# Three-layer GNN with GRU cells: first and last instructions rearranged, two groups' first layer taken up sooner, and one node state turned by VectorE and DRAM instead of TensorE

## The diff under test

It has three parts.

The sequence of items from index 36 on. Before: (3,10), (1,14), (2,12), (3,11), (1,15), (2,13), (3,12), (2,14), (2,15), then (3,13) to (3,15). After: (1,14), (3,10), (1,15), (2,12), (3,11), (2,13), (2,14), (3,12), (2,15), then (3,13) to (3,15). Work that prepares the first layer of groups 14 and 15 is placed by a fixed number of steps ahead of it, and so moves one and two steps forward with it; the flip of group 15's first nodes is three steps ahead in place of four.

The state (1,15) joins the bounced ones: a VectorE block transpose and DRAM in place of eight TensorE transposes and a VectorE copy.

The ends. At the start, gate constants are formed after the first low parts, the low weights of gate n come before the low part of u, ScalarE forms the high nodes of group 3 ahead of a state's high part, and VectorE forms group 4's mean and variance and group 5's first statistics at the end of step 3. In the last item, VectorE alone forms `kept` in full width into the free PSUM bank ps_turn, adds x, and makes the fresh part in full width in PSUM; only the result is made in two halves. Before, GpSimd made one half of `kept`, VectorE the other, and tanh, x and the fresh part went by halves.

```diff
 ORDER = ([(1, 0), (1, 1), (1, 2), (2, 0), (1, 3), (2, 1), (3, 0)]
-         + [i for g in range(4, GROUPS) for i in ((1, g), (2, g - 2), (3, g - 3))]
-         + [(2, GROUPS - 2), (2, GROUPS - 1)] + [(3, g) for g in range(GROUPS - 3, GROUPS)])
+         + [i for g in range(4, GROUPS - 2) for i in ((1, g), (2, g - 2), (3, g - 3))][:-1]
+         + [(1, GROUPS - 2), (3, GROUPS - 6), (1, GROUPS - 1), (2, GROUPS - 4), (3, GROUPS - 5), (2, GROUPS - 3),
+            (2, GROUPS - 2), (3, GROUPS - 4), (2, GROUPS - 1)] + [(3, g) for g in range(GROUPS - 3, GROUPS)])
...
-BOUNCED_STATES = [(1, g) for g in range(4, GROUPS - 1)]
+BOUNCED_STATES = [(1, g) for g in range(4, GROUPS)]
...
-FLIP = ({(0, g): 7 if g == 5 else AT[1, g] - 4 for g in BOUNCED_FIRST}
+FLIP = ({(0, g): 7 if g == 5 else AT[1, g] - (3 if g == GROUPS - 1 else 4) for g in BOUNCED_FIRST}
...
-                for cols in [slice(0, N)] if n < ITEMS - 1 else [half_of(0), half_of(1)]:
-                    to = bank if n < ITEMS - 1 else r_sb
-                    act.activation(to[:, cols], bank[:, cols], ACT.Tanh,
+                to = bank if n < ITEMS - 1 else ps_r[(n - 1) % 2]
+                act.activation(to[:, :], bank[:, :], ACT.Tanh,
...
                     if NORM_A[g] < m and g == 3:
                         normalise(g, (2, 3))
+                        nodes0_hi(g)
...
+                dve.tensor_tensor(ps_turn[:, :], z_sb[:, n % 2, :], state[:, LAYERS - 1, g % SLOTS, :],
+                                  ALU.mult).then_inc(s_kept, 1)
...
+                dve.scalar_tensor_tensor(out=kept[:, (ITEMS - 1) % 2, :], in0=ps_turn[:, :], scalar=1.0 / H_SCALE,
+                                         in1=x_turned[:, g % SLOTS, :], op0=ALU.mult, op1=ALU.add).then_inc(s_with_x, 1)
...
+                t = ps_r[(n - 1) % 2][:, :]
+                dve.wait_ge(s_tanh, n + 1)
+                dve.scalar_tensor_tensor(out=t, in0=z_sb[:, n % 2, :], scalar=1.0, in1=t,
                                          op0=ALU.subtract, op1=ALU.mult).then_inc(s_fresh, 1)
...
+                if m == 0:
+                    weights_lo(NN)
                 if it is not None:
                     u_lo(it)
-                if m == 0:
-                    weights_lo(NN)
...
                     if NODES0_LO[3] == m:
                         nodes0_lo(3)
-                    if g in TURNED_FIRST:
+                    elif g in TURNED_FIRST:
                         mean_and_variance(g)
...
+                if NODES0_LO[3] == m:
+                    for g in at_step(STATS_B, m):
+                        mean_and_variance(g)
+                    first_statistics(m)
...
-            gate_constants()
             nodes0_lo(0)
             first_parts0_lo()
+            gate_constants()
...
-                if b1 is not None:
+                if b1 is not None and b1 != ORDER[-1]:
                     kept_part(b1)
```

More of the change, by code:

```diff
@@ L183, in build @@
             sem("s_bias"))
-        s_top, s_kept_last = sem("s_top"), sem("s_kept_last")
+        s_top = sem("s_top")
         s_prod, s_rows, s_wturn, s_whi, s_wlo = (
@@ L574, in gate_n @@
                 bank = ps_n[n % 2]
-                for cols in [slice(0, N)] if n < ITEMS - 1 else [half_of(0), half_of(1)]:
-                    to = bank if n < ITEMS - 1 else r_sb
-                    act.activation(to[:, cols], bank[:, cols], ACT.Tanh,
-                                   bias=bias_ih[:, NN:NN + 1], scale=back_scale[:, NN:NN + 1]).then_inc(s_tanh, 1)
+                to = bank if n < ITEMS - 1 else ps_r[(n - 1) % 2]
+                act.activation(to[:, :], bank[:, :], ACT.Tanh,
+                               bias=bias_ih[:, NN:NN + 1], scale=back_scale[:, NN:NN + 1]).then_inc(s_tanh, 1)
             def u_hi(it):
@@ L620, in step @@
                 for g in at_step(NODES0_HI, m):
-                    nodes0_hi(g)
+                    if g != 3:
+                        nodes0_hi(g)
                 if b1 is not None:
@@ L778, in last_kept, with last_with_x, last_fresh @@
                 g = GROUPS - 1
-                cols = half_of(1)
                 dve.wait_ge(s_z, n + 1)
-                dve.tensor_tensor(kept[:, n % 2, cols], z_sb[:, n % 2, cols], state[:, LAYERS - 1, g % SLOTS, cols],
-                                  ALU.mult).then_inc(s_kept_last, 1)
-            def last_with_x(half):
-                n = ITEMS - 1
[L786 to L801, removed]
+                dve.tensor_tensor(ps_turn[:, :], z_sb[:, n % 2, :], state[:, LAYERS - 1, g % SLOTS, :],
+                                  ALU.mult).then_inc(s_kept, 1)
+            def last_with_x():
+                g = GROUPS - 1
+                dve.wait_ge(s_kept, ITEMS)
+                dve.wait_ge(s_xt[g % SLOTS], (g // SLOTS + 1) * 16)
+                dve.scalar_tensor_tensor(out=kept[:, (ITEMS - 1) % 2, :], in0=ps_turn[:, :], scalar=1.0 / H_SCALE,
+                                         in1=x_turned[:, g % SLOTS, :], op0=ALU.mult, op1=ALU.add).then_inc(s_with_x, 1)
+            def last_fresh():
+                n = ITEMS - 1
+                t = ps_r[(n - 1) % 2][:, :]
+                dve.wait_ge(s_tanh, n + 1)
+                dve.scalar_tensor_tensor(out=t, in0=z_sb[:, n % 2, :], scalar=1.0, in1=t,
                                          op0=ALU.subtract, op1=ALU.mult).then_inc(s_fresh, 1)
@@ L807, in last_result @@
                 cols = half_of(half)
-                dve.wait_ge(s_fresh, n + 1 + half)
-                dve.wait_ge(s_with_x, g + 2)
+                dve.wait_ge(s_fresh, n + 1)
+                dve.wait_ge(s_with_x, g + 1)
                 dve.wait_ge(s_store[g % SLOTS], g // SLOTS * 16)
-                dve.tensor_tensor(result[:, g % SLOTS, cols], kept[:, n % 2, cols], r_sb[:, cols],
+                dve.tensor_tensor(result[:, g % SLOTS, cols], kept[:, n % 2, cols], ps_r[(n - 1) % 2][:, cols],
                                   ALU.subtract).then_inc(s_state, 1)
@@ L841, in flip, with first_statistics @@
                               src.rearrange("p (a s i) -> p i a s", i=GPG, s=Q)).then_inc(s_flip, 1)
+            def first_statistics(m):
+                for g in at_step(STATS_A, m):
+                    if STATS_B[g] > m:
+                        norm_stats(g, range(2))
             def step(m, back):
@@ L864, in step @@
                         nodes0_lo(3)
-                    if g in TURNED_FIRST:
+                    elif g in TURNED_FIRST:
                         mean_and_variance(g)
-                for g in at_step(STATS_A, m):
-                    if STATS_B[g] > m:
-                        norm_stats(g, range(2))
+                if NODES0_LO[3] != m:
+                    first_statistics(m)
                 for g in at_step(ADJACENCY, m):
@@ L883, in step @@
                     last_kept()
-                    last_with_x(1)
-                    last_with_x(0)
+                    last_with_x()
                 elif b1 is not None and b1[0] == LAYERS:
@@ L891, in step @@
                 if b1 == ORDER[-1]:
+                    last_fresh()
                     for half in range(2):
-                        last_fresh(half)
                         last_result(half)
@@ L980, in kept_part @@
                 wait_before(pool, s_state, n - 1)
-                cols = slice(0, N) if it != ORDER[-1] else half_of(0)
-                pool.tensor_tensor(kept[:, n % 2, cols], z_sb[:, n % 2, cols], state[:, layer - 1, g % SLOTS, cols],
+                pool.tensor_tensor(kept[:, n % 2, :], z_sb[:, n % 2, :], state[:, layer - 1, g % SLOTS, :],
                                    ALU.mult).then_inc(s_kept, 1)
```

## The program it belongs to

```python
h = jnp.maximum(_layernorm(x), 0.0)
A = (adj != 0).astype(x.dtype)
for i in range(3):
    m = jnp.einsum('bnd,de->bne', h, weight[i])
    aggr = jnp.einsum('bst,bsd->btd', A, m)
    gi, gh = aggr @ w_ih.T + b_ih, h @ w_hh.T + b_hh   # each split into r, z, n
    r, z = sigmoid(i_r + h_r), sigmoid(i_z + h_z)
    n = jnp.tanh(i_n + r * h_n)
    h = (1.0 - z) * n + z * h
return x + h
```

## Where the time went without the edit

| | before |
|---|---|
| median of three runs | 243.34 us |
| the profiled execution: its time / its span | 242.84 us / 241.0 us |
| PE busy | 230.8 us (96%) |
| DVE busy | 201.9 us (84%) |
| ACT busy | 194.1 us (81%) |
| POOL busy | 160.8 us (67%) |
| granted TensorE clock, mean | 0.998 |

### One profiled run, no edit

How to read it: one execution, slowest core, us unless ns; L and a number is a source line. 1 busy time by engine, 2 the same in 40 slices (tenths; PEclk the granted TensorE clock), 3 DMA queues, 4 the chain that set the end, 5 groups by cost and what they waited for, 6 DMA issues and landing times. The chain is left out here.

```text
span 241.0 us, 4679 instructions
## 1 busy us (share of the span) xinstructions
PE 230.8 (96%) x1487; PEld 120.7 (50%) x1487; DVE 201.9 (84%) x425; ACT 194.1 (81%) x328; POOL 160.8 (67%) x173
## 2 busy tenths in 40 slices
PE   7799989999999999999999999999999999999981
PEld 3445545554454555454454555454554555554530
DVE  2999998888989989797979899797969678585786
ACT  2698888999899898889899898889876776776662
POOL 1857778797977958686868869676648265344521
PEclk9999999999999999999999999999999999999999
DMA  6945230206776655466557456545456643301012
GB/s 227 337 150 166 93 132 3 88 6 157 232 130 199 103 178 113 91 198 107 155 90 212 72 156 153 149 100 80 131 87 174 90 131 43 133 3 44 3 45 87
DMA packets 64936, 29.21 MB, mean 121 GB/s; under 512 B 47888, under 2 KB 53904, under 8 KB 64912
## 3 DMA queue, kind: packets, MB, share of 16 engines
q1 hardware_dynamic: 64624, 28.32, 46.7%
q10 hardware_dynamic: 288, 0.59, 0.8%
HBM read 18.94 MB, written 9.96 MB: 120 GB/s over the span
## 5 line engine op out<-in xcount | busy, mean ns | idle before, releaser
L982 POOL TENSOR_TENSOR kept<-z_sb,state 128x512 f32<-128x512 f32 (+1 forms) x48 | 60.7, 1265 | 58.0 <-ACT z_sb L561 50.6
L578 ACT ACTIVATE ps_n<-ps_n,w_hid_sb,back_scale 128x512 f32<-128x512 f32 x47 | 35.2, 750 | 31.2 <-PE ps_n L454 31.1
L756 DVE SCALAR_TENSOR_TENSOR ps_n<-z_sb,ps_n 128x512 f32<-128x512 f32 x47 | 32.3, 688 | 25.5 <-ACT ps_n L578 25.4
L561 ACT ACTIVATE z_sb<-ps_z,gate_bias,back_scale 128x512 f32<-128x512 f32 x48 | 37.3, 778 | 1.4 <-PE ps_z L360 1.4
L988 POOL TENSOR_TENSOR parts<-state,parts 128x512 f16<-128x512 f32 x32 | 37.3, 1166 | 1.4 <-ACT parts L590 1.4
L568 ACT ACTIVATE r_sb<-ps_r,gate_bias,back_scale 128x512 f32<-128x512 f32 x48 | 37.0, 772 | 0.2 <-PE ps_r L360 0.2
L749 DVE SCALAR_TENSOR_TENSOR ps_n<-ps_n,bhn_scaled,r_sb 128x512 f32<-128x512 f32 x48 | 36.0, 750 | 0.0
L742 DVE SCALAR_TENSOR_TENSOR u<-ps_u,u 128x512 f16<-128x512 f32 x48 | 32.6, 679 | 0.1
L543 ACT ACTIVATE normed<-x_all,shift,inv_std 128x128 f32<-128x128 f32 x64 | 27.8, 501 | 4.9 <-POOL shift L959 4.9
L584 ACT ACTIVATE u<-ps_u 128x512 f16<-128x512 f32 x48 | 28.9, 602 | 1.9 <-PE ps_u L401 1.8
L400 PE MATMUL ps_u<-adj_one,nodes 128*128 128x128 f16 x192 | 26.6, 219 | 0.0
(11 more groups left out here) (113 smaller groups left out, 540.6 us busy)
## 6 DMA issues: line engine op xcount, KB each, us to landing
bounce<-flipped SPq DMA_DIRECT2D x88, 64.0 KB, 2.9
x_all<-in_x_n SPq DMA_DIRECT2D x16, 256.0 KB, 3.6
adj_int<-in_adj SPq DMA_DIRECT2D x16, 256.0 KB, 4.0
x_turned<-in_x_f SPq DMA_DIRECT2D x16, 256.0 KB, 3.5
out_h<-result SPq DMA_DIRECT2D x15, 256.0 KB, 3.1
parts<-bounce SPq DMA_DIRECT2D x11, 256.0 KB, 2.8
nodes<-bounce SPq DMA_DIRECT2D x11, 256.0 KB, 2.8
w_in_sb<-in_w_in ACTq DMA_DIRECT2D x1, 384.0 KB, 4.2
```

What stands on the lines that cost most here:

```text
L561: act.activation(z_sb[:, n % 2, :], ps_z[n % 2][:, :], ACT.Sigmoid, bias=gate_bias[:, Z:Z + 1], scale=back_scale[:, Z:Z + 1]).then_inc(s_z, 1)
L578: act.activation(to[:, cols], bank[:, cols], ACT.Tanh, bias=bias_ih[:, NN:NN + 1], scale=back_scale[:, NN:NN + 1]).then_inc(s_tanh, 1)
L756: dve.scalar_tensor_tensor(out=ps_n[n % 2][:, :], in0=z_sb[:, n % 2, :], scalar=1.0, in1=ps_n[n % 2][:, :], op0=ALU.subtract, op1=ALU.mult ...
L982: pool.tensor_tensor(kept[:, n % 2, cols], z_sb[:, n % 2, cols], state[:, layer - 1, g % SLOTS, cols], ALU.mult).then_inc(s_kept, 1)
```

## Forecast, written ahead of the run

The prediction took TensorE to bound the kernel from about 40 to 230 us. Its terms, 0.45 + 0.1 + 0.4 + 0.1 - 0.1 = 0.95 us saved, gave 242.4 us, range 241.7 to 243.1 us.

## On the chip

Change in run time: +0.37%.

| | before | after |
|---|---|---|
| median, six runs each | 243.36 us | 244.39 us |
| range of the six runs | 243.31 to 243.76 us | 244.14 to 244.52 us |
| the profiled execution: time / span | 242.84 / 241.0 us | 244.14 / 242.3 us |
| PE busy | 230.8 us | 231.2 us |
| DVE busy | 201.9 us | 206.2 us |

The ratio is 1.0037 (95% interval 1.0027 to 1.0048): the kernel became slower by about 0.9 us, and the medians are 1.03 us apart.

What follows compares the result with a forecast made beforehand.

Steps and rivals of the forecast that it cites:

- a turn less: State (1,15) leaves TensorE for DRAM: the next matmul's start moves from 202.35 to 201.90, so 0.45 us go.
- TensorE bounds the kernel: From about 40 to 230 us TensorE shows no idle time, at full granted clock; work taken from it counts in full.
- The state (2,14) gets a step more: In the new sequence, state (2,14) has one more step before its use, worth perhaps 0.1 us.
- Start: Group 3's transposes waited 0.61 us for VectorE; high nodes formed sooner and statistics moved behind give 0.4 us back.
- The swaps before step 1: Before step 1, swaps only trade places on a VectorE without a gap: 0 within 0.1 us.
- Allowance of 0.1 us for the denser preparation of groups 14 and 15: Three groups' work packed into seven steps in place of nine: 0.1 us allowed for delays of TensorE.
- The strongest way to a slower kernel: Steps 28 to 38: VectorE or ScalarE half a microsecond late in several, TensorE waiting each time; 244.1 us, slower 0.06.
- End: Last item on VectorE, in full width with two result halves, ends near 238.7 in place of 238.81: 0.1 us less.

## Review

### Why the prediction was wrong

The prediction was 242.4 us (241.7 to 243.1), 0.95 us faster; the kernel took 244.39 us against 243.36, ratio 1.0037.

**Main cause.** TensorE, which sets the time, got new waits for engines whose work the change had only moved. A step here is the time from TensorE's first aggregation matmul of one item to that of the next. Waits for GpSimd made step 5 longer by 1.10 us, waits for VectorE the steps 29 and 32 by 0.45 and 0.38 us, and 0.28 us of waiting for GpSimd came ahead of step 0. They outweigh the gains, 0.45 us for a turn less and 0.76 us in step 3. The new sequence of items with the state through DRAM, put alone into the old kernel, made it 0.27% slower (0.14% to 0.41%). With group 4's variance and the gate constants put back where they were, the changed kernel's loss fell from 0.37% to 0.12%; with group 15's second statistics and group 13's adjacency moved a step later as well, it was gone (ratio 0.9997, 0.9986 to 1.0007).

**TensorE bounds the kernel, and a turn less is 0.45 us: right.** Step 41, where the turn of (1,15) was, is 4.33 us in place of 4.78, and TensorE has no wait for the DRAM path.

**The state (2,14) gets a step more, worth 0.1 us: over-sized, it was 0.03.** Steps 45 and 46 together are 10.20 us in place of 10.23. TensorE had no wait there to win back: step 45 fell from 5.42 to 4.78 us and step 46 rose from 4.81 to 5.42 only because three matmuls of a reset gate, which had stood ahead of one aggregation, now stand behind it.

**Start, 0.4 us back from the early high nodes and the statistics moved behind: wrong, the steps 3 to 8 lost 0.3 us.** Step 3 even gained 0.76 us, most of it since VectorE's subtraction no longer met GpSimd's low state: I had taken its 1.23 us as given, and it is 0.69 without that meeting. But I followed the moved work only to the engine that was relieved, and not to those who wait for it. The variance, 1.57 us later, feeds a power on GpSimd (the variance to the minus one half) of 1.02 us, behind which stand `kept` (z times the old state) and the low part of the state in program order, and TensorE's transposes waited 1.10 us for a low state two steps on. With the variance alone put back, the kernel took 243.88 us, and steps 1 to 46 were 0.36 us shorter. It isn't 1.1, because the early high nodes have a price of their own: they put GpSimd's low state beside VectorE's mean, which then took 1.14 us in place of 0.17. Step 5 got 0.73 us back and step 4 lost 0.34.

**The swaps before step 1 only trade places, 0 within 0.1 us: wrong.** VectorE had no gap, but the swap changed which of its operations run beside which of GpSimd's. The second of three GpSimd operations that scale weight rows took 1.11 us in place of 0.61 beside VectorE's low nodes, and TensorE waited 0.28 us for it. From the first statistics to the first aggregation it is 7.50 and 7.51 us in the two traces with the gate constants moved, and 7.00 to 7.24 us in the six with them in their old place, so the swap costs 0.26 to 0.51 us by the traces. How much of it counts in the time is uncertain: the two pairs of kernels that differ only in it are 0.01% and 0.12% apart.

**Allowance of 0.1 us for the denser preparation of groups 14 and 15: mis-sized, it was 0.83 us.** This and the start missed by about 0.7 us each. I had counted busy time over a stretch, where it just fits. The strongest way to a slower kernel that I named, VectorE or ScalarE late in the steps 28 to 38 and 244.1 us, is what happened in its kind, through VectorE and in two steps, the 29 and 32; that its 244.1 us lies near the result is luck, as the rest of the loss came from the start. No wait for ScalarE is in it: the result, which frees TensorE's PSUM bank, is the last of a chain, and in step 31 an adjacency of 0.40 us took 1.38 beside a GpSimd operation. With group 15's statistics and group 13's adjacency moved a step later in the kernel with only the new sequence, step 32 was 4.82 us in place of 5.16, but step 29 still 5.13 in place of 5.23, as the addition of x then met GpSimd's operation and took 1.64 us in place of 0.68.

The page "SBUF — State Buffer" of the Trainium skill, section "SBUF: two separate sides", says that VectorE and GpSimd share a port pair which one of them holds for a whole instruction while the other is blocked; on VectorE's side it concerns operations with two SBUF inputs, and those in a mode that uses both ports. This case agrees for the addition of x, which has two SBUF inputs: its 1.64 us ended 0.54 us after GpSimd's operation, somewhat less than it takes when alone (0.68). The adjacency has one SBUF input; its 1.38 us ended 0.29 us after GpSimd's operation (0.40 when alone), as if it belonged to the operations concerned, but no trace shows in which mode it runs. In one kind of place the traces differ: an addition of x that started 0.21 us after GpSimd's power on four elements a partition kept its 0.68 us and ended 0.30 us ahead of the power. There the measurement decides: beside the power, VectorE lost nothing.

**End, 0.1 us less: under-sized for VectorE, open for the kernel.** VectorE's last item is 0.38 us shorter. From step 47 to the span's end the four experiments with the new end have 10.75 to 10.79 us where the two with the old one have 10.96 and 10.99, which makes 0.2 us; but the trace of the kernel before, with the old end too, has 10.65, and against it there is no gain. What is lost of the 0.38 us lies behind VectorE's last operation. A likely reason, not tested, is that the two halves of the result end 0.33 us apart in place of 0.79, so that their stores overlap less with the work.

**What stays open.** The sequence alone costs 0.38 us by its trace and 0.6 us by the times (its interval begins at 0.34). With the two pieces of VectorE's work moved a step later as well, the steps 1 to 46 took 213.20 us, no more than the 213.26 before, and still the kernel was 0.19% slower (0.09% to 0.29%). So about 0.5 us of what the times show lies outside these steps, and no run says where. The state through DRAM was never tried without the new sequence, nor the early high nodes or the new end alone. Whether GpSimd's earlier work for group 14 is the whole of what remains in step 29 wasn't tried either.

### What to carry to other kernels

Before moving a small operation out of a busy engine's way, follow its output: if it feeds a queue that runs in program order without slack, its delay is passed to everything in that queue, and comes out at another engine some steps later (here 1.57 us in, 1.10 us out, two steps on). In a saturated pipeline busy sums over a stretch are not enough: list what stands ahead of the one operation that frees the bottleneck's buffer, and which operations of VectorE and GpSimd meet. When a row of the profile is longer than others of its kind, look for what runs beside it before you reckon with its length. Compare two traces by the start of each step on the bottleneck engine: here the listed steps add up to the difference of the spans within 0.02 us. It compares two executions only, and says nothing of what differs between executions of one kernel.

### What the hardware showed that I had not expected

- A VectorE operation that starts while GpSimd's low part of a state or low nodes (128x512) run can be held until these are through: the mean (four elements a partition) ended 0.03 us after GpSimd's, the adjacency 0.28 to 0.29, the addition of x 0.54 to 0.56. So the loss depends on how early in GpSimd's operation it starts, and hardly on its own length: the adjacency took 1.38 us when it started 0.07 us after GpSimd's, and 0.67 when it started 0.77 us after; the mean went from 0.17 to 1.14 us, the addition of x from 0.68 to 1.64.
- Not every operation is held. The statistics beside such an operation took 0.44 us for two, and the low part of u, which has one input in PSUM, kept 0.68 to 0.69 us in all 47 places of the trace after where it started beside a GpSimd operation.
- It goes the other way too: GpSimd's scaled rows took 1.11 us in place of 0.61 beside a VectorE subtraction of 0.69 us, and GpSimd's low part of the state 1.40 in place of 1.16 where an adjacency started with it.
- Moving VectorE's work to avoid one such meeting made another: the cost stayed with the GpSimd operation and hit the next VectorE operation.
- Three executions with the same program up to the first aggregation reached it at 11.74, 12.24 and 12.30 us, with the first input's statistics starting at 4.74, 5.05 and 5.06 us. Half a microsecond before step 0 is no evidence by itself.
